# Expert biases in 128-column matmuls from three bf16 rows, output row numbers on GpSimd

## The chip, the cores and the metric

The kernel runs on one core of a Trainium2 chip. The metric is the device time of one execution in microseconds (us). The median of three runs of the kernel before is 906.95 us (905.25 to 909.27).

## The reference, cut to what matters

The program passes x (32 sequences, 256 positions, 128 features) through four layers with residuals: a small graph network, a recurrent layer of 256 steps, a graph convolution, and a mixture of eight experts. The change is in the last one:

```
logits = xn @ Wr + br                      # xn: layer norm of x
top_vals, top_idx = top_k(logits, 2); w = softmax(top_vals)
y = 0
for e in range(8):
    h = gelu(xn @ W1[e] + b1[e])           # 128 -> 256
    y = y + (h @ W2[e] + b2[e]) * w_full[..., e]     # 256 -> 128
x = x + y
```

There are 8192 tokens. Each has a pair of experts out of 28.

## The kernel before, in words

The stages follow one another. The first graph network runs to about 80 us, the recurrence (`four_groups`, 32 groups of 8 steps) to about 550 us. Then comes the graph convolution with the routing (`aggregate`, `project`, `score`, `places` on TensorE, `rows`, `route`, `assign` on VectorE, `normalise` on ScalarE), over 8 blocks F of 1024 tokens. GpSimd sends each block's rows to the DRAM tensor `xs_d`, sorted by pair of experts, with 8 indirect DMAs (`send`, 64 in all). From about 679 us on, the kernel works through 91 pages of 128 sorted rows. All tokens of a page have the same pair (va, vb).

A page t is one row tile `Xp` (features, normalised features, two weights of the experts, token number). On TensorE the page is `page_transpose(t+1)` (L916, one fp32 transpose of 128 columns), `layer1(t)`, `layer2(t-2)`, and `addresses(t+1)`, in which the sequencer works out the addresses of the page's operands; every fourth page it also loads register values from `off_i` (`load_offsets`), 12 for four pages. `layer1` is one bias matmul (L951, 512 columns) and 12 f16 matmuls of 128 columns (L956, L957, L958, four of each). `layer2` is one bias matmul (L967, 256 columns) and 12 f16 matmuls (L971 to L973). ScalarE evacuates the transpose, and makes `Gl` (gelu) and `ghi`. VectorE makes `xT`'s lower part, `glo`, and the combination: `ra` (L1554), `out_i` (L1555, the token number of each row, or a number out of bounds for a row that is not this page's), `outb` (L1557). GpSimd scatters `outb` by `out_i` to the output (L647). SP loads the pages, with `XR` = 7 buffers.

The biases are kept as three bf16 parts whose sum is the fp32 value. Before, all 16 half vectors of b1 (8 experts, two halves) lie in 48 rows (`b1T`), and those of b2 in `b2T`. A selector of ones and zeros (`sel1`, `sel2`, 48 rows, from constants) picks the rows of a pair, so that one matmul with a contraction over 48 rows adds all biases of the page:

```
mm(h[:].rearrange("p (i n) -> p i n", n=P), b1T[:], bc(sel1[:, bass.ds(vs, 4)].unsqueeze(2), [NK, 4, P]), start=True, ...)
mm(y[:, 0:2 * P].rearrange("p (j d) -> p j d", d=P), bc(sel2[:, bass.ds(vs, 1)], [NK, P]), b2T[:], start=True, ...)
```

These operands are prepared on GpSimd in `biases(part)`, 12 parts, one in each of the groups G = 10 to 21 of the recurrence. The biases' source `bb` comes in 9 small DMAs on SP early on. The first four groups of the recurrence also hold 16 fp32 matmuls (L800) that work out beta's share of the bias in `NK` rows.

Order on the engines is that of the program. SP's queue: loads, then for each group G of the recurrence the stores of `x2s` and `ys` and the load of the adjacency, then the convolution's loads, then the pages. GpSimd's queue: setup, recurrence work, 64 row DMAs with `norm_scale` (L626) between them, then 91 scatters.

Of the kernel before, what the change touches and what calls it, by code (L numbers as in the profile page):

```python
# [27 lines left out]
P = 128  # L28
# [27 lines left out]
NK = 48  # L56
# [19 lines left out]
K_M3 = K_TAB + 3 * NQ  # L76
K_J2 = K_M3 + 3
K_SEL = K_J2 + 2
K_TOK = K_SEL + E * E * 8
# [21 lines left out]
def build(nc, io):  # L101
    x_in, adj_in, out = io["x"], io["adj"], io["out"]

    with ExitStack() as ctx:
# [14 lines left out]

        xs_d = nc.dram_tensor("xs_d", (NQ * REG, ROW), F32, kind="Internal").ap()  # L120
# [9 lines left out]
        sel1, sel2 = sb("sel1", [NK, E * E * 4], BF16), sb("sel2", [NK, E * E * 4], BF16)  # L130
        b1T, b2T = sb("b1T", [NK, P], BF16), sb("b2T", [NK, 2, P], BF16)
        bb, bbr = sb("bb", [NK, 2 * P]), sb("bbr", [NK, 2 * P])
# [108 lines left out]
        def ring(name, n, shape, dt=F32):  # L241
# [28 lines left out]
        row_i, off_i = sb("row_i", [1, NPG], I32), sb("off_i", [1, NPG, 3], I32)  # L270
        combo = sb("combo", [1, NPG])
# [32 lines left out]
        (ht_ps, hts_ready, c_ps, x3_ready, m_aggr, rs_ready, nb_ready, xh_ready, xhT_ps, xnT_ready, tok_ready,  # L304
# [5 lines left out]
            "tok_ready", "logits_ps", "brg_ps", "brg_ready", "dif_ready", "th_ready", "oneh_ready", "rank_ps", "rank_read",  # L310
# [34 lines left out]
        def _(sp):  # L345
# [21 lines left out]
            for i in range(3):  # L367
                sp.dma_start(bb[16 * i:16 * i + 16, 0:P], io["L1_ffn_b1"].rearrange("e (c h) -> (e c) h", c=2)).then_inc(ld_bias, 16)
                for j in range(2):
                    sp.dma_start(bb[16 * i + 8 * j:16 * i + 8 * j + 8, P:], io["L1_ffn_b2"]).then_inc(ld_bias, 16)  # L370
# [11 lines left out]
            with sp.Fori(0, NGRP // 2 - 1) as it:  # L382
                for k in range(2):
                    group(it * 2 + k, k, True)
            for k in range(2):
                group(NGRP - 2 + k, k, False)
# [43 lines left out]
        def _(pool):  # L430
# [56 lines left out]
            tp.memset(zrow[:], 0.0)  # L487
            link(tp.memset(betak[:], 0.0))
# [5 lines left out]
            tp.tensor_copy(betak[:].rearrange("p (k x) -> p k x", x=NK + 1)[:, :, 0:33:16], bc(beta.unsqueeze(1), [P, 16, 3])).then_inc(beta_ready, 1)  # L494
# [68 lines left out]
            def biases(part):  # L563

                ts = tp.tensor_scalar
                m3 = lambda j: kons[0:NK, K_M3 + j:K_M3 + j + 1]
                if part == 0:
                    pool.wait_ge(ld_bias, 16 * 9)
# [6 lines left out]
                if part in (2, 3):  # L575
                    link(pw(bb[:], bb[:], bp[part - 2][:], ALU.subtract))
                    link(tp.tensor_copy(bp[part - 1][:], bb[:]))
                if part == 4:
                    pool.wait_ge(ld_kons, 16)
                    link(ts(bb[:], bp[0][:], m3(0), None, ALU.mult))  # L580
                if part in (5, 7):
                    link(ts(bbr[:], bp[part // 2 - 1][:], m3(part // 2 - 1), None, ALU.mult))
                if part in (6, 8):
                    link(pw(bb[:], bb[:], bbr[:], ALU.add))
                if part == 9:
                    link(tp.tensor_copy(sel1[:], kons[0:NK, K_SEL:K_SEL + E * E * 4]))
                    link(tp.tensor_copy(sel2[:], kons[0:NK, K_SEL + E * E * 4:K_TOK]))
                if part == 10:
                    link(tp.tensor_copy(b1T[:], bb[:, 0:P]))
                    link(ts(b2T[:, 0, :], bb[:, P:], kons[0:NK, K_J2:K_J2 + 1], None, ALU.mult))  # L590
                if part == 11:
                    ts(b2T[:, 1, :], bb[:, P:], kons[0:NK, K_J2 + 1:K_J2 + 2], None, ALU.mult).then_inc(biases_ready, 1)

            def prepare(G):

                if G == 2:
                    fold_squares()
                if 5 <= G < 10:
                    powers(G - 5)
                if 10 <= G < 22:  # L600
                    biases(G - 10)
# [26 lines left out]
            def send(F, half):  # L628

                if half == 0:  # L630
                    pool.wait_ge(slot_ready, F + 1)
                    pool.wait_ge(xh_ready, 2 * F + 2)
                    pool.wait_ge(tok_ready, F + 1)
# [6 lines left out]
            for F in range(NF):  # L640
# [3 lines left out]
                send(F, 1)  # L644
            for t in range(PAGES):
                pool.wait_ge(out_ready, t + 1)
# [5 lines left out]
        def _(pe):  # L652
# [97 lines left out]
            def four_groups(it, once):  # L750

                for q4 in range(4):
                    G, k = it * 4 + q4, q4 % 2
                    for s in range(STEPS):
# [39 lines left out]
                        if once and s in (0, 1, 2):  # L794
# [3 lines left out]
                            for n in ((0,), (1,), (2, 3))[s]:  # L798
                                n += 4 * q4
                                m = mm(beta_b[0:NK, 0:P], betak[:, n * NK:(n + 1) * NK], wst[:, n // 2, (n % 2) * P:(n % 2 + 1) * P],  # L800
# [117 lines left out]
            def load_offsets(t):  # L918
# [3 lines left out]
                    off_i[0:1, t:t + n, 0:3].rearrange("o t k -> o (t k)"), engines=[mybir.EngineType.PE], min_val=0, max_val=(E - 1) * P,  # L922
                    skip_runtime_bounds_check_because="offsets of experts and of their selectors come from a table of constants")
                for i in range(n):
                    va, vb, vs = values[3 * i:3 * i + 3]
                    offs[t + i] = va, vb, nc.s_assert_within(vs, 0, (E * E - 1) * 4,
                                                             skip_runtime_bounds_check_because="the number of a pair out of 64, times the width of its selector")

            def addresses(t):
# [3 lines left out]
                va, vb, _ = offs[t]  # L933
                lowered = nc.tensor.lower_ap
                for v in (va, vb):
                    for c in range(2):
                        for k in range(2):
                            lowered(w1[c][k][:, bass.ds(v, P)], for_matmul_weights=True)
                for v in (va, vb):
# [3 lines left out]
                lowered(sel1[:, bass.ds(offs[t][2], 4)])  # L943
                lowered(bc(sel2[:, bass.ds(offs[t][2], 1)], [NK, P]), for_matmul_weights=True)

            def layer1(t):
# [3 lines left out]
                va, vb, vs = offs[t]  # L950
# [10 lines left out]
            def layer2(t):  # L961
# [3 lines left out]
                va, vb, vs = offs[t]  # L965
# [12 lines left out]
            pe.wait_ge(biases_ready, 1)  # L978
# [15 lines left out]
        def _(act):  # L994
# [56 lines left out]
            def four_groups(it, once):  # L1051
                for q4 in range(4):
                    G, k = it * 4 + q4, q4 % 2
                    for s in range(STEPS):
# [25 lines left out]
                        if once and q4 < 3 and s in (3, 4, 5):  # L1080
# [6 lines left out]
                            else:  # L1087
                                act.wait_ge(prep_ready, 1)
                                act.wait_ge(ld_bias, 16 * 9)
# [20 lines left out]
            def normalise(F):  # L1110
# [3 lines left out]
                for i in range(NT):  # L1114
                    a = av(tile[:, i, P:2 * P], tile[:, i, 0:P], ACT.Identity, scale=rs_m[k][:, i:i + 1], bias=nb_m[k][:, i:i + 1])
                    if i % 4 == 3:
                        a.then_inc(xh_ready, 1)
                av(tile[:, :, 2 * P + 2:], bc(kons[:, K_TOK + NT * F:K_TOK + NT * (F + 1)].unsqueeze(2), [P, NT, 2]), ACT.Copy).then_inc(tok_ready, 1)
# [67 lines left out]
        def _(dve):  # L1186
# [342 lines left out]
            v.tensor_copy(off_i[:, :, 0:2], spread[0:1, 1:3, :].rearrange("p k t -> p t k"))  # L1529
            v.tensor_copy(combo[:], spread[0:1, 2, :])  # L1530
            link(v.tensor_scalar(low_ok[:], spread[:, 3, :], pi, None, ALU.is_le))
            v.scalar_tensor_tensor(out=valid[:], in0=spread[:, 4, :], scalar=pi, in1=low_ok[:], op0=ALU.is_gt, op1=ALU.mult)
            link(v.scalar_tensor_tensor(out=combo[:], in0=spread[0:1, 1, :], scalar=float(E), in1=combo[:], op0=ALU.mult, op1=ALU.add))
            v.tensor_scalar(off_i[:, :, 2], combo[:], 4.0 / P, None, ALU.mult).then_inc(table_ready, 1)
# [13 lines left out]
            def combine(t):  # L1548
# [6 lines left out]
                v.tensor_scalar(out_i[t % 4][:], x[:, 2 * P + 2:2 * P + 3], valid[:, t:t + 1], float(SKIP), ALU.mult, ALU.add)  # L1555
# [14 lines left out]
def constants():  # L1570
# [20 lines left out]
    chosen = np.zeros((2, P, E, E, 4), np.float32)  # L1591
    for part in range(3):
        for i in range(16):
            row = 16 * part + i
            k[row, K_M3 + part] = 1
            k[row, K_J2 + i // 8] = 1
            chosen[0, row, i // 2, :, i % 2] = 1
            chosen[0, row, :, i // 2, 2 + i % 2] = 1
            if i // 8 == 0:
                chosen[1, row, i % 8, :, 0] = 1  # L1600
            else:
                chosen[1, row, :, i % 8, 0] = 1
    k[:, K_SEL:K_TOK] = chosen.transpose(1, 0, 2, 3, 4).reshape(P, -1)
# [25 lines left out]
```

## Time and profile before

| | us |
|---|---|
| median of three runs | 906.95 |
| profiled execution | 906.43 |
| its span, first to last instruction | 904.6 |
| PE busy (of the span) | 738.6 (82%) |
| DVE busy | 619.0 (68%) |
| ACT busy | 435.2 (48%) |
| POOL busy | 300.9 (33%) |

PE is TensorE's matmul side and PEld its weight loads, DVE VectorE, ACT ScalarE, POOL GpSimd, SP the engine that issues most DMAs. A matmul's time in the profile is from its start to its end in a pipeline, so a group's mean is not its share of the engine. What a matmul costs in a stream is the distance between its start and that of the next. PEclk is the granted clock of TensorE, 1.00 being 2.4 GHz and 0.50 being 1.2 GHz.

### The profile page before, as it was taken

To read this page: it belongs to the slowest core of one execution; us is meant where nothing else is said; L and a number is where in the kernel's file an instruction comes from. 1 tells how busy PE (TensorE), PEld (TensorE's weight loads), DVE (VectorE), ACT (ScalarE), POOL (GpSimd) and SP (SyncE) were. 2 spreads that over 40 slices of the span, in tenths; PEclk is the share of its full clock that TensorE was granted. 3 is DMA by queue.
4 is the path that set the end of the run, shared out by engine and by line. 5 is a ranking of instruction groups with operands and counts; after the bars stand their busy time and mean duration, and the time that the engine had idled before them with its cause. 6 is when DMAs were issued, how large, how long until landed. Compare 5 with 4: busy or idle time off the path is not lost.

```text
span 904.6 us, 23497 instructions
## 1 busy us (share of the span) xinstructions
PE 738.6 (82%) x7614; PEld 495.9 (55%) x7614; DVE 619.0 (68%) x3016; ACT 435.2 (48%) x1587; POOL 300.9 (33%) x467
## 2 busy tenths in 40 slices
PE   0995988788887878888888886898628999999994
PEld 0774555454444544454454554776515777777772
DVE  6334777777777777777777773798754777777773
ACT  1113554544444444444445441556405666767672
POOL 5600121232222212222111121288871444444443
PEclk9996555555555555555555555999657999999997
DMA  5990110111101011111101113465222333233320
GB/s 138 181 287 16 31 43 30 42 36 41 41 29 41 29 41 35 41 31 38 41 29 43 32 29 122 154 201 197 88 102 67 83 82 89 85 88 85 89 72 1
DMA packets 78703, 66.69 MB, mean 74 GB/s; under 512 B 8542, under 2 KB 75365, under 8 KB 78613
## 3 DMA queue, kind: packets, MB, share of 16 engines
q1 hardware_dynamic: 71011, 52.65, 21.6%
q0 software_dynamic: 5984, 12.74, 4.0%
q8 instruction: 35, 0.57, 0.3%
q10 hardware_dynamic: 1642, 0.49, 0.2%
q14 instruction: 31, 0.25, 0.1%
HBM read 40.28 MB, written 27.32 MB: 75 GB/s over the span
## 4 chain that ended last, share of the span: by engine, by line
PE 43%; DVE 22%; ACT 15%; POOL 9%; issue 8%; DMA 1%; SPq 0%; DVEq 0%; POOLq 0%; ACTq 0%
PE pb L760 10%; DVE pb L1384 7%; POOL xs_d L635 7%; ACT tanh_c L1062 5%; DVE h L1386 5%; ACT GC L1058 4%; PE pb L956 3%; PE pb L951 3%; PE pb L971 3%; ACT S L1060 3%; PE pb L792 2%; PE pb L958 2%; PE pb L957 2%; PE pb L972 2%; PE pb L973 2%
## 5 line engine op out<-in xcount | busy, mean ns | idle before, releaser
L760 PEld LDWEIGHTS pb<-h,vp 128*128 128x128 bf16 x3840 | 141.8, 106 | 193.8 <-DVE h L1386 185.6
L760 PE MATMUL pb<-h,vp 128*128 128x32 f16 x3840 | 171.6, 190 | 57.0 <-DVE h L1386 40.9
L647 POOL DMA_INDIRECT out<-outb,out_i x91 | 89.1, 979 | 129.7 <-DVE outb L1557 126.4
L1058 ACT ACTIVATE GC<-pb 128x32 f32<-128x32 f32 x256 | 51.2, 200 | 145.0 <-PE pb L760 145.0
L738 PE MATMUL pb<-xbuf,us 128*128 128x256 f32 x198 | 117.4, 698 | 0.0
L1545 DVE SCALAR_TENSOR_TENSOR glo<-Gl,pw,ghi 128x512 f16<-128x512 f32 x91 | 68.4, 752 | 64.5 <-ACT ghi L1175 64.5
L1384 DVE TENSOR_TENSOR_SCAN pb<-S,GC 128x64 f32<-128x64 f32 x256 | 77.0, 301 | 41.5 <-ACT S L1060 27.5
L1062 ACT ACTIVATE tanh_c<-pb 128x32 f32<-128x32 f32 x256 | 50.6, 198 | 94.1 <-DVE pb L1384 94.1
L1386 DVE SCALAR_TENSOR_TENSOR h<-S,tanh_c 128x32 f16<-128x32 f32 x256 | 49.2, 192 | 67.5 <-ACT tanh_c L1062 67.5
L1169 ACT ACTIVATE Gl<-pb,pw 128x512 f32<-128x512 f32 x91 | 62.6, 687 | 59.3 <-PE pb L958 59.3
L635 POOL DMA_INDIRECT xs_d<-stg,slot x64 | 62.6, 979 | 25.7 <-issue 18.5
L605 POOL TENSOR_TENSOR dinv<-degs,mhalf 128x2 f32<-128x2 f32 x32 | 22.2, 695 | 141.1 <-DVE degs L1339 141.1
L956 PE MATMUL pb<-xT,w 128*128 128x128 f16 x364 | 68.1, 224 | 0.0
L958 PE MATMUL pb<-xT,w 128*128 128x128 f16 x364 | 67.2, 222 | 0.0
L957 PE MATMUL pb<-xT,w 128*128 128x128 f16 x364 | 67.2, 222 | 0.0
L971 PE MATMUL pb<-w,ghi 128*128 x364 | 67.1, 223 | 0.0
L1175 ACT ACTIVATE ghi<-Gl,pw 128x512 f16<-128x512 f32 x91 | 65.7, 722 | 3.0
L972 PE MATMUL pb<-w,ghi 128*128 x364 | 66.2, 220 | 0.0
L973 PE MATMUL pb<-w,glo 128*128 x364 | 66.2, 220 | 0.0
L610 POOL TENSOR_TENSOR ve_x<-mv_x,eps 128x2 f32<-128x2 f32 x32 | 6.3, 196 | 169.4 <-DVE mv_x L1373 169.4
L1060 ACT ACTIVATE S<-pb 128x64 f32<-128x64 f32 x256 | 58.4, 228 | 0.0
L1389 DVE TENSOR_TENSOR h<-hs,h 128x32 f16<-128x32 f32 x256 | 51.7, 202 | 8.9
(314 smaller groups left out, 1655.3 us busy)
## 6 DMA issues: line engine op xcount, KB each, us to landing
Xp<-xs_d SPq DMA_DIRECT2D x91, 130.0 KB, 2.1
adjn<-in_adj SPq DMA_DIRECT2D x32, 256.0 KB, 2.6
x_d<-x2s SPq DMA_DIRECT2D x33, 128.0 KB, 1.8
y_d<-ys SPq DMA_DIRECT2D x33, 128.0 KB, 1.8
yr<-y_d SPq DMA_DIRECT2D x16, 256.0 KB, 3.8
x2r<-x_d SPq DMA_DIRECT2D x16, 256.0 KB, 5.4
X<-in_x SPq DMA_DIRECT2D x4, 912.0 KB, 16.3
xs_d<-zrow SPq DMA_DIRECT2D x1, 3640.0 KB, 13.2
```

Of the source, the lines that this page charges most:

```text
L635: pool.indirect_dma_start(xs_d, bass.IndirectOffsetOnAxis(slot[F % NBUF][:, i:i + 1], 0), stg[F % NBUF][:, i, :], None).then_inc(rows_sent ...
L647: pool.indirect_dma_start(out_rows, bass.IndirectOffsetOnAxis(out_i[t % 4][:, 0:1], 0), outb[t % 4][:], None, bounds_check=B * T - 1, oob_ ...
L738: mm(o, us[:, q, :], xbuf[:], start=False, stop=False, skip_group_check=True)
L760: return mm(o, vp[p][:, q, :], h[:], start=False, stop=True, skip_group_check=True)
L956: mm(o, w1[c][0][:, bass.ds(v, P)], x[:, 0:P], start=False, stop=False, skip_group_check=True)
L957: mm(o, w1[c][0][:, bass.ds(v, P)], x[:, P:], start=False, stop=False, skip_group_check=True)
L971: mm(o, gh[:, 2 * j + c, :], w2[c][0][:, bass.ds(v, P)], start=False, stop=False, skip_group_check=True)
L1058: av(GC[:, :, 0], g_bank[k][:, cols], ACT.Tanh, scale=1 / SC)
L1060: av(S[:, :, :, 1], io_v[k][:, :, cols], ACT.Sigmoid, scale=1 / SC).then_inc(gates_ready, 1)
L1062: av(tanh_c[:], CC[:, :, 1], ACT.Tanh).then_inc(tanh_ready, 1)
L1384: v.tensor_tensor_scan(scan_flat(CC), scan_flat(S[:, 0]), scan_flat(GC[:]), 0.0, ALU.mult, ALU.add).then_inc(cell_ready, 1)
L1386: v.scalar_tensor_tensor(out=h1[:], in0=S[:, 1, :, 1], scalar=SC, in1=tanh_c[:], op0=ALU.mult, op1=ALU.mult).then_inc(h1_ready, 1)
```

## The change

- `layer1`: the 512-column bias matmul goes. Each of the four blocks of 128 columns gets its own bias matmul from three rows: weights `b1t[c][:, va or vb]` (3x128), moving operand ones (3x128).
- `layer2`: the 256-column bias matmul goes. Each of the two blocks gets one: weights ones (3x128), moving `b2t[:, va or vb]`.
- The parts are put into this layout by DMAs: `bp[i]` to `bias_d` in DRAM (3), back to `b1t` and `b2t` (3), on SP between the stores of group 29 and of group 30 of the recurrence. `NK` falls from 48 to 16, the loads of `bb` from 9 to 3, `biases(part)` from 12 parts to 4. The selectors and their constants go.
- Register values for four pages fall from 12 to 8. Operands with an address from a register rise from 10 to 14 in a page.
- `out_i` is made by GpSimd in its own queue before each scatter, with waits for the page's load and for the scatter four pages earlier; SP also waits for it (`index_ready`) before it loads into the same `Xp` buffer.
- In `normalise`, the copy of the token numbers (L1118) moves from the end to between the first and the second four tiles, and its semaphore `tok_ready` goes.
- The page table on DVE loses three small instructions on `combo`.

```
-NK = 48
+NK = 16
...
+            sp.wait_ge(biases_ready, 1)
+            for i in range(3):
+                sp.dma_start(bias_d[i], bp[i][:]).then_inc(ld_bias, 16)
+            sp.wait_ge(ld_bias, 16 * 6)
+            for c in range(2):
+                sp.dma_start(b1t[c][:].rearrange("p (e h) -> p e h", h=P), bias_d[:, E * c:E * c + E, 0:P]).then_inc(ld_bias, 16)
+            sp.dma_start(b2t[:].rearrange("p (e h) -> p e h", h=P), bias_d[:, 0:E, P:]).then_inc(ld_bias, 16)
...
                 if t >= XR:
+                    sp.wait_ge(index_ready, t - XR + 1)
                     sp.wait_ge(out_ready, t - XR + 1)
...
             for t in range(PAGES):
+                pool.wait_ge(page_loaded[t % XR], 16 * (t // XR + 1))
+                if t >= 4:
+                    pool.wait_ge(out_stored[t % 4], 16 * (t // 4))
+                tp.tensor_scalar(out_i[t % 4][:], Xp[t % XR][:, 2 * P + 2:2 * P + 3], valid[:, t:t + 1], float(SKIP), ALU.mult, ALU.add).then_inc(index_ready, 1)
+                pool.wait_ge(index_ready, t + 1)
                 pool.wait_ge(out_ready, t + 1)
...
-                mm(h[:].rearrange("p (i n) -> p i n", n=P), b1T[:], bc(sel1[:, bass.ds(vs, 4)].unsqueeze(2), [NK, 4, P]),
-                   start=True, stop=False, skip_group_check=True)
                 for j, v in enumerate((va, vb)):
                     for c in range(2):
                         o = h[:, (2 * j + c) * P:(2 * j + c + 1) * P]
+                        mm(o, b1t[c][:, bass.ds(v, P)], ones3[:, 0:P], start=(j == 0 and c == 0), stop=False, skip_group_check=True)
...
-                mm(y[:, 0:2 * P].rearrange("p (j d) -> p j d", d=P), bc(sel2[:, bass.ds(vs, 1)], [NK, P]), b2T[:], start=True, stop=False, skip_group_check=True)
                 for j, v in enumerate((va, vb)):
                     o = y[:, j * P:(j + 1) * P]
+                    mm(o, ones3[:, 0:P], b2t[:, bass.ds(v, P)], start=(j == 0), stop=False, skip_group_check=True)
```

## Rows read from the trace of the kernel before

**Rows 1.** Windows: us, then PE, PEld, DVE, ACT, POOL busy, PEclk, DMA share, GB/s.

```profile
600.00:630.00 30.00, 26.10 (x157) 20.32 (x155) 25.82 (x164) 17.66 (x46) 24.23 (x23) 1.00 0.64 205
720.00:760.00 40.00, 39.94 (x478) 28.86 (x474) 28.04 (x88) 27.68 (x54) 17.62 (x18) 1.00 0.31 86
```

**Rows 2.** The chain that ended last from 560 us on: start, us, what.

```profile
584.47 1.25 POOL xs_d L635
...
675.82 2.47 DMA xs_d<-stg,slot
```

**Rows 3.** PE's timeline over a page: start, us, what.

```profile
779.89 0.22 PE L958 MATMUL pb<-xT,w 128*128 128x128 f16 x1
780.04 0.28 PE L967 MATMUL pb<-b2T,sel 48*128 48x256 bf16 x1
780.25 0.23 PE L971 MATMUL pb<-w,ghi 128*128 x1
...
780.88 0.22 PE L973 MATMUL pb<-w,glo 128*128 x1
780.93 0.28 PE L916 MATMUL pb<-const,Xp 128*128 128x128 f32 x1
781.15 0.39 PE L951 MATMUL pb<-sel,b1T 48*128 x1
781.47 0.23 PE L956 MATMUL pb<-xT,w 128*128 128x128 f16 x1
...
782.24 0.28 PE L967 MATMUL pb<-b2T,sel 48*128 48x256 bf16 x1
...
784.66 0.28 PE L967 MATMUL pb<-b2T,sel 48*128 48x256 bf16 x1
```

**Rows 4.** PEld's timeline in the same page.

```profile
781.48 0.10 PEld L957 LDWEIGHTS pb<-xT,w 128*128 x1
781.53 0.10 PEld L958 LDWEIGHTS pb<-xT,w 128*128 x1
```

**Rows 5.** PE's timeline in the convolution stage.

```profile
592.71 0.27 PE L871 MATMUL pb<-earlier,onesh 128*128 128x224 f16 x1
592.91 0.38 PE L837 MATMUL pb<-brow,ones 3*128 3x512 bf16 x1
593.23 1.16 PE L840 MATMUL pb<-gnn_wT,hts 128*128 128x128 f32 x8
...
595.63 0.60 PE L849 MATMUL pb<-const,stg 128*128 128x128 f32 x4
```

**Rows 6.** PE's timeline in the recurrence, at the lower clock.

```profile
83.94 0.42 PE L734 MATMUL pb<-ones,brow 3*128 3x256 bf16 x1
84.29 0.80 PE L738 MATMUL pb<-xbuf,us 128*128 128x256 f32 x1
```

**Rows 7.** Waits of the weight loads over the whole run: total us, times, longest.

```profile
PEld pb L956 <- issue: 21.2, 91, 0.4
PEld pb L916 <- issue: 4.0, 22, 0.3
PEld pb L840 <- issue: 3.6, 16, 0.2
```

**Rows 8.** Groups on GpSimd by form: busy, mean ns; idle before.

```profile
L647 POOL DMA_INDIRECT out<-outb,out_i x91 | 89.1, 979 | 129.7 <-DVE outb L1557 126.4 <-issue 3.3
L543 POOL TENSOR_SCALAR pw<-pw 128x1 f32<-128x1 f32 x1 | 0.4, 357 | 0.1
```

**Rows 9.** SP's queue at the end of the recurrence.

```profile
519.41 0.40 SPq L380 DMA_DIRECT2D adjn<-in_adj  x1
524.78 0.38 SPq L375 DMA_DIRECT2D x_d<-x2s  x1
```

**Rows 10.** Groups from 560 to 690 us and from 690 to 890 us: busy, mean ns.

```profile
L1118 ACT ACTIVATE stg<-kons 128x16 f32<-128x16 f32 x8 | 1.6, 201 | 0.0
...
L1555 DVE TENSOR_SCALAR out_i<-Xp,valid 128x1 uint32<-128x1 f32 x88 | 17.9, 203 | 0.0
```

More of the change, by code:

```diff
@@ L75 @@
 K_TAB = K_BASE + NQ
[L76 to L79, printed above, removed]
+K_TOK = K_TAB + 3 * NQ
 K_PI = K_TOK + B * T // P
@@ L117, in build @@
         y_d = nc.dram_tensor("y_d", ((NGRP + 1) * STEPS * B, D), F32, kind="Internal").ap()
+        bias_d = nc.dram_tensor("bias_d", (3, NK, 2 * P), BF16, kind="Internal").ap()
         xs_d = nc.dram_tensor("xs_d", (NQ * REG, ROW), F32, kind="Internal").ap()
@@ L129, in build @@
         w2 = [[sb(f"w2_{c}{k}", [P, E * P], F16) for k in range(2)] for c in range(2)]
-        sel1, sel2 = sb("sel1", [NK, E * E * 4], BF16), sb("sel2", [NK, E * E * 4], BF16)
-        b1T, b2T = sb("b1T", [NK, P], BF16), sb("b2T", [NK, 2, P], BF16)
-        bb, bbr = sb("bb", [NK, 2 * P]), sb("bbr", [NK, 2 * P])
+        b1t = [sb(f"b1t{c}", [3, E * P], BF16) for c in range(2)]
+        b2t = sb("b2t", [3, E * P], BF16)
+        bb = sb("bb", [NK, 2 * P])
         bp = [sb(f"bp{i}", [NK, 2 * P], BF16) for i in range(3)]
@@ L366, in _ @@
             sp.wait_ge(prep_ready, 1)
[L367 to L370, printed above, removed]
+            for c in range(2):
+                sp.dma_start(bb[E * c:E * c + E, 0:P], io["L1_ffn_b1"][:, c * P:(c + 1) * P]).then_inc(ld_bias, 16)
+            sp.dma_start(bb[0:E, P:], io["L1_ffn_b2"]).then_inc(ld_bias, 16)
             sp.dma_start(xs_d.rearrange("(q r) w -> r q w", r=REG)[0:P], zrow[:].unsqueeze(1).to_broadcast([P, NQ, ROW])).then_inc(rows_zeroed, 16)
@@ L384, in _ @@
                     group(it * 2 + k, k, True)
+            sp.wait_ge(biases_ready, 1)
+            for i in range(3):
+                sp.dma_start(bias_d[i], bp[i][:]).then_inc(ld_bias, 16)
+            sp.wait_ge(ld_bias, 16 * 6)
+            for c in range(2):
+                sp.dma_start(b1t[c][:].rearrange("p (e h) -> p e h", h=P), bias_d[:, E * c:E * c + E, 0:P]).then_inc(ld_bias, 16)
+            sp.dma_start(b2t[:].rearrange("p (e h) -> p e h", h=P), bias_d[:, 0:E, P:]).then_inc(ld_bias, 16)
             for k in range(2):
@@ L487, in _ @@
             tp.memset(zrow[:], 0.0)
+            tp.memset(bb[:], 0.0)
             link(tp.memset(betak[:], 0.0))
@@ L565, in biases @@
                 ts = tp.tensor_scalar
-                m3 = lambda j: kons[0:NK, K_M3 + j:K_M3 + j + 1]
                 if part == 0:
-                    pool.wait_ge(ld_bias, 16 * 9)
+                    pool.wait_ge(ld_bias, 16 * 3)
                     pool.wait_ge(bsum_ready, 1)
@@ L574, in biases @@
                     link(tp.tensor_copy(bp[0][:], bb[:]))
[L575 to L592, printed above, removed]
+                if part == 2:
+                    link(pw(bb[:], bb[:], bp[0][:], ALU.subtract))
+                    link(tp.tensor_copy(bp[1][:], bb[:]))
+                if part == 3:
+                    link(pw(bb[:], bb[:], bp[1][:], ALU.subtract))
+                    tp.tensor_copy(bp[2][:], bb[:]).then_inc(biases_ready, 1)
             def prepare(G):
@@ L599, in prepare @@
                     powers(G - 5)
-                if 10 <= G < 22:
+                if 10 <= G < 14:
                     biases(G - 10)
@@ L921, in load_offsets @@
                 _, values = nc.values_load_multi_w_load_instructions(
-                    off_i[0:1, t:t + n, 0:3].rearrange("o t k -> o (t k)"), engines=[mybir.EngineType.PE], min_val=0, max_val=(E - 1) * P,
+                    off_i[0:1, t:t + n, 0:2].rearrange("o t k -> o (t k)"), engines=[mybir.EngineType.PE], min_val=0, max_val=(E - 1) * P,
                     skip_runtime_bounds_check_because="offsets of experts and of their selectors come from a table of constants")
                 for i in range(n):
-                    va, vb, vs = values[3 * i:3 * i + 3]
-                    offs[t + i] = va, vb, nc.s_assert_within(vs, 0, (E * E - 1) * 4,
-                                                             skip_runtime_bounds_check_because="the number of a pair out of 64, times the width of its selector")
+                    offs[t + i] = values[2 * i], values[2 * i + 1]
             def addresses(t):
@@ L932, in addresses @@
                     load_offsets(t)
-                va, vb, _ = offs[t]
+                va, vb = offs[t]
                 lowered = nc.tensor.lower_ap
@@ L938, in addresses @@
                             lowered(w1[c][k][:, bass.ds(v, P)], for_matmul_weights=True)
+                    for c in range(2):
+                        lowered(b1t[c][:, bass.ds(v, P)], for_matmul_weights=True)
                 for v in (va, vb):
@@ L942, in addresses @@
                             lowered(w2[c][k][:, bass.ds(v, P)])
-                lowered(sel1[:, bass.ds(offs[t][2], 4)])
-                lowered(bc(sel2[:, bass.ds(offs[t][2], 1)], [NK, P]), for_matmul_weights=True)
+                    lowered(b2t[:, bass.ds(v, P)])
             def layer1(t):
@@ L977, in _ @@
             pe.wait_ge(wlo_ready, E)
-            pe.wait_ge(biases_ready, 1)
+            pe.wait_ge(ld_bias, 16 * 9)
             addresses(0)
@@ L1088, in four_groups @@
                                 act.wait_ge(prep_ready, 1)
[L1089 removed]
+                                act.wait_ge(ld_bias, 16 * 3)
                                 a = av(squared[0:NK, 0:P], bb[:, 0:P], ACT.Square, accum_out=folded[0:NK, 3:4])
@@ L1115, in normalise @@
                     a = av(tile[:, i, P:2 * P], tile[:, i, 0:P], ACT.Identity, scale=rs_m[k][:, i:i + 1], bias=nb_m[k][:, i:i + 1])
-                    if i % 4 == 3:
+                    if i == 3:
                         a.then_inc(xh_ready, 1)
-                av(tile[:, :, 2 * P + 2:], bc(kons[:, K_TOK + NT * F:K_TOK + NT * (F + 1)].unsqueeze(2), [P, NT, 2]), ACT.Copy).then_inc(tok_ready, 1)
+                        av(tile[:, :, 2 * P + 2:], bc(kons[:, K_TOK + NT * F:K_TOK + NT * (F + 1)].unsqueeze(2), [P, NT, 2]), ACT.Copy)
+                a.then_inc(xh_ready, 1)
             def normed_evacuate(f):
@@ L1528, in _ @@
             v.tensor_copy(row_i[:], spread[0:1, 0, :])
-            v.tensor_copy(off_i[:, :, 0:2], spread[0:1, 1:3, :].rearrange("p k t -> p t k"))
-            v.tensor_copy(combo[:], spread[0:1, 2, :])
+            v.tensor_copy(off_i[:], spread[0:1, 1:3, :].rearrange("p k t -> p t k"))
             link(v.tensor_scalar(low_ok[:], spread[:, 3, :], pi, None, ALU.is_le))
-            v.scalar_tensor_tensor(out=valid[:], in0=spread[:, 4, :], scalar=pi, in1=low_ok[:], op0=ALU.is_gt, op1=ALU.mult)
-            link(v.scalar_tensor_tensor(out=combo[:], in0=spread[0:1, 1, :], scalar=float(E), in1=combo[:], op0=ALU.mult, op1=ALU.add))
-            v.tensor_scalar(off_i[:, :, 2], combo[:], 4.0 / P, None, ALU.mult).then_inc(table_ready, 1)
+            v.scalar_tensor_tensor(out=valid[:], in0=spread[:, 4, :], scalar=pi, in1=low_ok[:], op0=ALU.is_gt, op1=ALU.mult).then_inc(table_ready, 1)
             dve.wait_ge(table_ready, 1)
@@ L1590, in constants @@
     k[:, K_TAB:K_TAB + 3 * NQ] = np.diff(values, axis=1, append=values[:, -1:]).reshape(-1)
[L1591 to L1603, printed above, removed]
     k[:, K_TOK:K_TOK + B * T // P] = np.arange(B * T).reshape(-1, P).T - SKIP
```

18 lines of the change are left out of this document (8 added, 10 removed).

## The prediction

> **What bounds the kernel now.** I read the windows first. In the pages TensorE is busy 39.94 of 40 us at clock 1.00, VectorE 28.04, ScalarE 27.68, GpSimd 17.62 [rows 1]. The reader is to see one full engine and three with a quarter of the time or more to spare. Then the chain that ended last: before the pages it runs over GpSimd's 64 row DMAs, from 584.47 us until the last one's landing from 675.82 us on [rows 2], and no instruction on TensorE that this change touches lies on it there. So the change is worth what it does to TensorE's time per page, times 91 pages.
>
> Then PE's timeline of one page [rows 3]. A page lasts from L967 at 780.04 to L967 at 782.24, 2.20 us. Every fourth, in which register values are loaded, takes 2.42 (782.24 to 784.66). The weight loads of neighbouring f16 matmuls start 0.05 to 0.06 us apart (781.48, 781.53) [rows 4], which is what 128 columns take at 2.4 GHz (128 / 2400 = 0.053 us). So the weight load is hidden behind the matmul ahead. Then I looked for starts that lie further apart than the columns explain:
>
> - L958 to L967: 0.15 for 128 columns, 0.10 too much (entering the 48-row matmul).
> - L967 to L971: 0.21 for 256 columns (0.107), 0.10 too much (leaving it).
> - L916 to L951: 0.22. A transpose of this form takes 0.11 in a stream of four (L849: 0.60 in all, 0.27 of it the last one's duration) [rows 3, 5]. 0.11 too much.
> - L951 to L956: 0.32 for 512 columns (0.213), 0.11 too much.
> - L973 to L916, from f16 to fp32 with 128 rows on both sides: 0.05, nothing too much.
>
> All five are in [rows 3]. The four gaps are 0.42 us of a 2.20 us page: 24 x 0.056 + 0.11 + 0.213 + 0.107 + 0.42 = 2.19, so nothing else is in it. They sit where the contraction goes between 128 rows and few rows, and nowhere else. The waits show the same: the first L956 load of each page stood idle 21.2 us in 91 times, 0.23 each, for nothing but issue [rows 7].
>
> **The change part by part.**
>
> Bias matmuls. The columns stay the same: 4 x 128 for 512 and 2 x 128 for 256. What changes is the number of islands of few rows between matmuls of 128 rows: from 2 to 6, so from 4 crossings to 12. Is a crossing as dear with 3 rows, in bf16, with plain operands? The trace has it twice. In the convolution L871 (224 columns, 0.093 us) to the 3-row L837 takes 0.20, 0.11 too much, and L837 (512 columns, 0.213) to L840 takes 0.32, again 0.11 too much [rows 5]; L840's load waits 3.6 us in 16 times for issue [rows 7]. In the recurrence, at 1.2 GHz, the 3-row L734 (256 columns, 0.213 us, last of three) with neither operand broadcast is followed by L738 after 0.35, 0.14 too much [rows 6]. Unrounded, the entry from an f16 matmul costs 0.15 - 0.056 = 0.094, that from the transpose 0.11, and an exit 0.105 (mean of 0.103 and 0.107). After the change five entries of a page are of the first kind: 5 x 0.094 + 0.11 + 6 x 0.105 = 1.21 us, less the 0.41 of before: +0.80 us a page, or 0.10 for each of 8 more crossings; x 91 = 72.8 us. With 0.09 and 0.11 as bounds of a crossing it is 65.5 and 80.1. The matmul ahead of the crossing into L967 has 128 columns, so a short one does not hide it.
>
> A rule of the Trainium skill bears on this. "TensorEngine Tiling (Array Packing)", section "Key Properties", says that changing the tiling mode drains the engine, and up to 32, up to 64 and 128 rows are different modes there. By that rule each of the 12 crossings costs, as the rows have it. "TensorE: Matmul & The Clock Gate", section "Step-by-step: what each phase is for", says that weight loads are pulled ahead of running matmuls when they go to the background buffer. By that alone no crossing would cost anything, which is the first rival below.
>
> Register values and addresses on TensorE's sequencer. Pages with a load are 0.22 us longer [rows 3], 22 times (L916 waits for issue 4.0 us in 22 times [rows 7]), 4.8 us in all. With 8 values for 12 I take a third off, 1.6 us; the bounds are 0 and 4.8, since a slower page may hide all of it. Four more addresses a page stand against it. In three pages of four, addresses leave no gap ahead of L916 (0.05) [rows 3], so I put them at nothing; their cover is the queue of matmuls already issued, which grows.
>
> `out_i` on GpSimd. The nearest rows for 128x1 are 0.36 us on GpSimd [rows 8] and 0.20 us on VectorE [rows 10]. GpSimd then has 0.98 [rows 8] + 0.36 = 1.34 us of work in a page; with issue gaps I put it at 1.7, an estimate, against 2.2 us. Its own waits are for a page loaded long ago and a scatter of four pages ago. Queued behind them is only the scatter, which waits for `out_ready` anyway. SP's new wait is for an index older than the output it already waits for, as the scatter's order is index first. VectorE gains 0.20 us a page it does not need. On the path it counts once, in the tail: about -0.1 us. I take -0.1; the bounds are -0.2 and +0.4 (the index on the path of the last page).
>
> Preparation. The 8 parts of `biases` that go lie in recurrence groups where GpSimd waits for VectorE: nothing. The six new DMAs on SP come after the adjacency load at 519.41 and ahead of the store at 524.78 [rows 9]; at 0.4 us each to issue [rows 9] and 2.5 us to land between the two threes, as the last row DMA takes [rows 2], they need about 4.9 of the 5.4 us free, and behind them is queued the store of `x2s`, which nobody wants until a group later. Without that cover it would be 1 us. TensorE's wait for them is over 150 us before the pages. The page table's three small instructions end before the last row DMA does [rows 2]: nothing. The copy of token numbers, 0.20 us [rows 10], now stands before the second half of `normalise`. In block 0 that is on the path to the first row DMA: +0.2. Later blocks queue behind GpSimd. The fp32 matmuls L800 keep their columns; 32 fewer weight columns save between 0 and 1 us, I take -0.3.
>
> Sum: 72.8 - 1.6 - 0.1 + 0.2 - 0.3 = +71.0 us. The profiled execution took 906.43 us (span 904.6), half a microsecond under the median of 906.95. 906.4 + 71.0 = 977.4; I say 977.
>
> **The rivals.**
>
> The gaps belong to the large or broadcast operands, not to the few rows (this ends faster). Each bias matmul of before has an operand with stride zero (L951, L967, L837), and none has after. Then all four gaps go: 0.42 us a page, 38 us, and with the loads 40: 867 us. GpSimd at 1.7 us and the others below 1.6 would just let a page of 1.8 us through. Against it: the plain L734 has its gap at the exit [rows 6], and weights and moving operand take turns in being the broadcast one while the gap stays [rows 3]. It decides as soon as a crossing with plain operands costs under 0.035 us (12 x 0.035 = 0.42, what the four cost now). 6 in 100.
>
> Half of it: the short 3-row stream shares one drain for entry and exit, so that an island costs 0.10. 6 islands cost 0.6 where 2 cost 0.42: +0.2 us a page, +16 us, with the small terms 921; halfway to the forecast 949. For it: all islands of the trace are 256 columns or longer, none has 128. Against it: the entry at L967 does not feel the length. 6 in 100, 1 of them within 0.5%.
>
> The clock falls. The drains leave TensorE's array idle between columns. At 1.2 GHz a page would be 24 x 0.107 + 0.213 + 0.64 + 12 x 0.14 = 5.1 us, +2.8 us, for all pages +255 us; for a tenth of the pages, 25 us, 1003 us. Against it: between 600 and 630 us TensorE is busy only 26.10 of 30 us and the clock stays at 1.00 [rows 1]. 5 in 100.
>
> GpSimd or its waits become the bound, which needs 3.0 us a page where 1.7 is worked out; 0.1 us above that is 9 us, 986 us. 2 in 100.
>
> **How the numbers follow.** The forecast has 81 in 100. Its own range, from the bounds of its terms, is 906.4 + 65.5 - 4.8 - 1 = 966 to 906.4 + 80.1 + 1 = 988. I widen to 958 and 994 to take in a part of the half case and of a clock that dips for a few pages. A measurement here tells 0.5% from no change. Slower by over 0.5%: 81 + 5 (half) + 5 + 2 = 93. Within: 1. Faster: 6.
>
> **What would show it.** In the changed profile, L951 and L967 are replaced by two groups with three rows, x364 and x182. The mean page is 3.0 to 3.1 us. Each start after a 3-row matmul, and each 3-row start after f16, lies 0.15 to 0.16 us after the one before. The weight loads idle for issue in all four blocks. PEclk stays 1.00, VectorE's busy time in 40 us falls from 28 to about 19 and GpSimd's idle time before the scatter grows. The time up to the first page is within 2 us of before. Wrong it would be if 3-row loads start during the matmul ahead (rival one), if only one side of an island shows a gap (rival two), or if PEclk is below 1.00 in the pages.

## The result: 24% slower, with TensorE's clock at its lower level in all pages

The changed kernel takes 1128.17 us (median of 8 runs, 1125.96 to 1129.03), the kernel before in the same runs 907.71 us. The ratio is 1.2424 (95% interval 1.2405 to 1.2443). The prediction was 977 us, with a range up to 994.

From the page of the profiled execution (1127.56 us, span 1125.7): the busy times, and PEclk in 40 slices of 28 us:

```profile
PE 960.1 (85%) x7978; PEld 600.2 (53%) x7978; DVE 613.8 (55%) x2922; ACT 444.9 (40%) x1587; POOL 322.0 (29%) x549
...
PEclk9975555555555555555589955555555555555555
```

After the convolution stage (the slices 8, 9, 9 in the middle of the row) the clock never comes back. Before the change it was 1.00 in the pages [rows 1]. Windows of the changed kernel, with the columns of [rows 1]:

```profile
660.00:680.00 20.00, 2.60 (x5) 0.71 (x5) 10.18 (x60) 0.21 (x1) 12.94 (x14) 0.50 0.26 94
680.00:700.00 20.00, 18.17 (x111) 10.16 (x112) 5.61 (x14) 8.36 (x15) 2.06 (x4) 0.50 0.21 58
800.00:840.00 40.00, 40.00 (x264) 24.09 (x263) 13.22 (x34) 14.89 (x27) 10.65 (x17) 0.50 0.15 41
```

TensorE waits for the last row DMAs (2.60 us busy of 20), is at 0.50 when the first page comes, and stays there, though it is busy all the time. The kernel before meets the same wait and gets out of it. Its windows over the same stretch:

```profile
682.67:690.00 7.33, 7.17 (x48) 4.92 (x49) 2.20 (x5) 5.25 (x10) 0.00 (x0) 0.50 0.17 49
690.00:700.00 10.00, 9.98 (x119) 7.41 (x117) 6.38 (x20) 6.68 (x13) 2.96 (x3) 0.96 0.20 55
```

PE's timeline of one page of the changed kernel, which answers to [rows 3]:

```profile
901.03 0.42 PE L913 MATMUL pb<-const,Xp 128*128 128x128 f32 x1
901.38 0.28 PE L950 MATMUL pb<-ones,b1t 3*128 3x128 bf16 x1
901.59 0.29 PE L951 MATMUL pb<-xT,w 128*128 128x128 f16 x1
901.67 0.31 PE L952 MATMUL pb<-xT,w 128*128 128x128 f16 x1
901.78 0.31 PE L953 MATMUL pb<-xT,w 128*128 128x128 f16 x1
902.02 0.28 PE L950 MATMUL pb<-ones,b1t 3*128 3x128 bf16 x1
...
905.76 0.42 PE L913 MATMUL pb<-const,Xp 128*128 128x128 f32 x1
```

A page takes 905.76 - 901.03 = 4.73 us, against 2.25 on average before. 128 columns take 0.107 us here (901.67 to 901.78). L953 to the next L950 is 0.24, so entering costs 0.13 too much; L950 to L951 is 0.21, so leaving costs 0.10. The gaps stand on both sides of all six islands, as forecast. The first page starts at the same time in both kernels: its first layer at 682.78 us (before: 682.67). So everything is lost in the pages: 91 x 2.48 = 226 us, less a few us for the kernel before's own stretch at 0.50. 221 were measured between the two profiled executions.

### The profile page after: what moved, and what is told of

The parts are those of the page before. It is cut to its first block, busy times and chain, and to the rows that moved or that the text cites. A ratio compares the mean times of both kernels' runs of the same rounds, so it can differ in the third digit from the quotient of the medians.

```text
span 1125.7 us, 24467 instructions
## 1 busy us (share of the span) xinstructions
PE 960.1 (85%) x7978; PEld 600.2 (53%) x7978; DVE 613.8 (55%) x2922; ACT 444.9 (40%) x1587; POOL 322.0 (29%) x549
## 4 chain that ended last, share of the span: by engine, by line
PE 54%; DVE 17%; ACT 12%; issue 7%; POOL 7%; DMA 1%; SPq 0%; DVEq 0%; POOLq 0%; ACTq 0%
PE pb L757 8%; PE pb L951 7%; PE pb L950 7%; DVE pb L1380 6%; POOL xs_d L626 5%; PE pb L966 5%; ACT tanh_c L1057 4%; DVE h L1382 4%; PE pb L953 3%; PE pb L952 3%; PE pb L964 3%; PE pb L968 3%; PE pb L967 3%; ACT GC L1053 3%; ACT S L1055 2%
## 5 line engine op out<-in xcount | busy, mean ns | idle before, releaser
L644 POOL DMA_INDIRECT out<-outb,out_i x91 | 91.9, 1010 | 314.8 <-DVE outb L1549 301.0
L953 PE MATMUL pb<-xT,w 128*128 128x128 f16 x364 | 114.3, 314 | 0.0
L968 PE MATMUL pb<-w,glo 128*128 x364 | 114.3, 314 | 0.0
L967 PE MATMUL pb<-w,ghi 128*128 x364 | 114.3, 314 | 0.0
L952 PE MATMUL pb<-xT,w 128*128 128x128 f16 x364 | 114.3, 314 | 0.0
L966 PE MATMUL pb<-w,ghi 128*128 x364 | 109.2, 300 | 0.0
L951 PE MATMUL pb<-xT,w 128*128 128x128 f16 x364 | 104.2, 286 | 0.0
L950 PE MATMUL pb<-ones,b1t 3*128 3x128 bf16 x364 | 102.9, 283 | 0.2 <-DVE xT L1532 0.2
L950 PEld LDWEIGHTS pb<-ones,b1t 3*128 x364 | 35.7, 98 | 74.3 <-issue 73.8
L951 PEld LDWEIGHTS pb<-xT,w 128*128 x364 | 37.2, 102 | 42.6
```

What stands on the lines that cost most here:

```text
L950: mm(o, b1t[c][:, bass.ds(v, P)], ones3[:, 0:P], start=(j == 0 and c == 0), stop=False, skip_group_check=True)
L952: mm(o, w1[c][0][:, bass.ds(v, P)], x[:, P:], start=False, stop=False, skip_group_check=True)
L953: m = mm(o, w1[c][1][:, bass.ds(v, P)], x[:, 0:P], start=False, stop=True, skip_group_check=True)
L966: mm(o, gh[:, 2 * j + c, :], w2[c][0][:, bass.ds(v, P)], start=False, stop=False, skip_group_check=True)
L967: mm(o, gh[:, 2 * j + c, :], w2[c][1][:, bass.ds(v, P)], start=False, stop=False, skip_group_check=True)
L968: m = mm(o, gl[:, 2 * j + c, :], w2[c][0][:, bass.ds(v, P)], start=False, stop=(c == 1), skip_group_check=True)
```

## The experiments

Theory 1 says that a crossing between few rows and 128 rows costs 0.10 us, and that 12 of them in a page also keep the clock down. Theory 2 puts it on the three rows, as too little work in a matmul.

**grouped.** The same instructions in another order. The kernel as changed has each bias matmul ahead of its block; this one:

```
+                for j, v in enumerate((va, vb)):
+                    for c in range(2):
+                        mm(h[:, (2 * j + c) * P:(2 * j + c + 1) * P], b1t[c][:, bass.ds(v, P)], ones3[:, 0:P], start=(j == 0 and c == 0), ...)
                 for j, v in enumerate((va, vb)):
                     for c in range(2):
                         o = h[:, (2 * j + c) * P:(2 * j + c + 1) * P]
-                        mm(o, b1t[c][:, bass.ds(v, P)], ones3[:, 0:P], start=(j == 0 and c == 0), ...)
```

The same in `layer2`.

> The changed kernel with its bias matmuls moved together: the four of three rows at the head of the first layer, the two at the head of the second. Same instructions, 4 crossings between few rows and 128 rows a page instead of 12. Theory 1 (the crossings leave the array idle so much that the clock isn't released): the pages run at 1.00 as before the change, a page takes about 2.2 us, 905 to 910 us in all. Theory 2 (matmuls of three rows, whatever their order, hold the clock down): clock 0.50, a page of 24 x 0.107 + 0.213 + 0.64 + 4 x 0.12 = 3.9 us, about 1055 us.

Measured: 905.43 us, ratio 0.9986 (0.997 to 1.0002). The whole loss is gone. PE's timeline (the profiled execution was the slowest of the 11, 912.66 us; its clock came up late, at about 702 us):

```profile
782.09 0.28 PE L913 MATMUL pb<-const,Xp 128*128 128x128 f32 x1
782.30 0.39 PE L949 MATMUL pb<-ones,b1t 3*128 3x128 bf16 x4
782.63 0.23 PE L953 MATMUL pb<-xT,w 128*128 128x128 f16 x1
...
784.30 0.28 PE L913 MATMUL pb<-const,Xp 128*128 128x128 f32 x1
```

The four take 0.33 us from the first one's start to L953's, where the one of 512 columns took 0.32 [rows 3]: between one 3-row matmul and the next there is no gap. The page is 2.21 us. Theory 2 falls.

**rows128.** No crossing at all: `b1t`, `b2t` and the ones get 128 rows, with zeros in rows 3 to 127 of `b1t` and `b2t`. The order of the change stays.

```
-        b1t = [sb(f"b1t{c}", [3, E * P], BF16) for c in range(2)]
+        b1t = [sb(f"b1t{c}", [P, E * P], BF16) for c in range(2)]
```

> The changed kernel with the operands of its six bias matmuls widened to 128 rows, of which 125 are zero in one operand: no crossing at all, order and columns as in the changed kernel. Theory 1 (crossings): clock 1.00, no gaps, a page of 30 x 0.056 + 0.11 = 1.8 us, about 870 us, if no other engine binds at 1.8 us. Theory 2 (little arithmetic in the bias matmuls holds the clock down): the zeros change nothing, clock 0.50, a page of 30 x 0.107 + 0.213 = 3.4 us, about 1015 us.

Measured: 900.67 us, ratio 0.9915 (0.9893 to 0.9936). The clock was 1.00 from about 688 us on and the gaps were gone; but the page took 2.15 us on average (40 x 31 / 576, from 800 to 840 us) instead of 1.8. GpSimd's timeline shows a new bound, the idle time before in brackets:

```profile
781.48 0.29 POOL L646 TENSOR_SCALAR out_i<-Xp,valid 128x1 uint32<-128x1 f32 x1
782.56 1.01 POOL L649 DMA_INDIRECT out<-outb,out_i  x1 [0.79 <-POOL out_i L646]
783.59 0.29 POOL L646 TENSOR_SCALAR out_i<-Xp,valid 128x1 uint32<-128x1 f32 x1
```

Its cycle is 783.59 - 781.48 = 2.11 us: 0.29 for the index, 0.79 until the scatter that waits for it begins, 1.01 for the scatter. The six bias matmuls are still bf16 between f16 ones, so the gaps don't come from the change of number format.

**split48.** The kernel before, its two bias matmuls cut into six in the places of the change, with 48-row selectors.

```
+                        mm(o, b1T[:], bc(sel1[:, bass.ds(vs + (2 * j + c), 1)], [NK, P]), start=(j == 0 and c == 0), ...)
```

> The kernel before with its two bias matmuls cut into six of 128 columns in the places that the change gives them, but with the selectors of 48 rows. Theory 1 (crossings, whatever the rows): 12 crossings, clock 0.50 in the pages, 4.7 us a page, about 1128 us. Theory 3 (three rows in islands are too little work, 48 are enough, or the changed dtype or layout matter): clock 1.00, 3.0 us a page, about 980 us.

Measured: 1130.25 us in one run. A window of it:

```profile
800.00:850.00 50.00, 50.00 (x328) 30.08 (x326) 15.97 (x50) 18.15 (x32) 10.61 (x11) 0.50 0.15 43
```

So three rows instead of 48, the layout, the DMAs that build it and the GpSimd part of the change are not needed for the loss. Cutting the matmul and spreading the parts is enough.

**pairs.** Bias matmuls of the first layer two by two, 8 crossings.

> The changed kernel with the bias matmuls of the first layer two by two, one pair per expert: 8 crossings a page. The crossings' own cost is 0.10 us each at 1.00. If 8 crossings still allow clock 1.00, a page takes 2.6 us and the time is 905 + 91 x 0.4 = 941 us; if not, 4.3 us and about 1090 us. Theory 1 leaves open which; a theory in which the number of three-row matmuls counts and not the crossings says as in the run with them grouped, 1.00.

Measured: 1087.64 us in one run, clock 0.50 in all pages:

```profile
800.00:850.00 50.00, 50.00 (x363) 33.13 (x362) 17.47 (x46) 19.75 (x35) 15.59 (x24) 0.50 0.17 47
```

The page has 31 matmuls, so it takes 50 x 31 / 363 = 4.27 us. 8 crossings a page are too many as well.

**warm.** Does the order lose the clock, or does it only not get it? 44 f16 matmuls that nobody reads, in the wait for the first page:

```
+            for i in range(44):
+                mm(PB[5][:], trih[:], w1[0][0][:, 0:4 * P], start=True, stop=True, skip_group_check=True)
```

> The changed kernel with 44 f16 matmuls of 512 columns on TensorE between the page table and the first page, whose result nobody reads, so that the first page begins at clock 1.00. Theory 1a (the sequence with 12 crossings can't hold the clock): it falls back to 0.50 within the first pages and the time is that of the changed kernel plus 0 to 5 us, 1128 to 1135 us. Theory 1b (it can hold the clock and only doesn't raise it from the lower level): the clock stays at 1.00, a page takes 3.0 us, 975 to 985 us.

Measured: 1127.59 us in one run. Its windows:

```profile
684.00:686.00 2.00, 1.56 (x15) 0.99 (x16) 0.49 (x2) 1.44 (x2) 0.00 (x0) 1.00 0.00 0
688.00:690.00 2.00, 1.43 (x13) 0.71 (x11) 1.11 (x3) 1.57 (x3) 0.00 (x0) 0.85 0.00 0
690.00:692.00 2.00, 2.00 (x16) 1.18 (x15) 0.53 (x2) 0.83 (x2) 0.00 (x0) 0.50 0.00 0
```

The clock fell at about 689.4 us. That looked like theory 1a, that 12 crossings can't hold it. But TensorE also stood idle twice in these first pages, for VectorE's `xT`:

```profile
684.44 0.23 PE L950 MATMUL pb<-ones,b1t 3*128 3x128 bf16 x1 [0.65 <-DVE xT L1534]
688.75 0.23 PE L950 MATMUL pb<-ones,b1t 3*128 3x128 bf16 x1 [0.57 <-DVE xT L1534]
```

**switch.** Both orders in one kernel, `inside` being the order of the change:

```
+                inside = 30 <= t < 60
```

> One kernel with both orders: bias matmuls of three rows together for pages 0 to 29 and from 60 on (4 crossings a page), as in the change for pages 30 to 59 (12 crossings). Theory 1 (12 crossings a page can't hold the clock even in a full stream): PEclk 1.00 up to page 29 with 2.2 us a page, then one short stretch at 3.0 us, then 0.50 with 4.7 us until page 60, and 1.00 again some 10 to 20 us later; about 905 + 30 x 2.5 = 980 us. Rival (the clock only failed to rise, or fell in the run with the warm start because of its waits): 1.00 throughout, 3.0 us a page in the middle, about 905 + 30 x 0.8 = 929 us.

Measured: 930.12 us in one run. Theory 1 had 980 us; its rival had 929 and was right to about a microsecond. Windows from before, within and after pages 30 to 59:

```profile
720.00:740.00 20.00, 19.97 (x281) 15.90 (x279) 13.89 (x37) 14.13 (x27) 12.57 (x18) 1.00 0.31 84
780.00:800.00 20.00, 20.00 (x206) 13.17 (x205) 10.35 (x26) 10.35 (x21) 11.42 (x14) 1.00 0.25 70
880.00:900.00 20.00, 20.00 (x284) 16.11 (x282) 14.12 (x37) 14.15 (x27) 12.62 (x18) 1.00 0.29 75
```

And PE's timeline within them, the change's own order at 1.00:

```profile
782.12 0.22 PE L961 MATMUL pb<-xT,w 128*128 128x128 f16 x1
782.27 0.23 PE L972 MATMUL pb<-b2t,ones 3*128 x1
782.43 0.23 PE L981 MATMUL pb<-w,ghi 128*128 x1
...
785.30 0.23 PE L972 MATMUL pb<-b2t,ones 3*128 x1
```

0.15 in, 0.16 out, and a page of 785.30 - 782.27 = 3.03 us. Theory 1a falls. What is left is theory 4: the order of the change keeps the clock if it has it, and doesn't raise it from 0.50.

**lead.** The order of the change from page 20 on (`inside = t >= 20`).

> The changed kernel, only that the bias matmuls of the first 20 pages stand together; pages 20 to 90 are the change as it is. Theory 4 (with 12 crossings a page TensorE holds the clock 1.00 if it has it, but doesn't get it from 0.50): 1.00 to the end, 3.0 us a page for 71 pages, 905 + 71 x 0.8 = 962 us. Rival (the clock held in the middle 30 pages of the run with both orders only because that stretch was short): it falls later, well above 970 us.

Measured: 961.87 us, ratio 1.0616 (1.0589 to 1.0643). 962 had been expected.

**late_group.** The reverse (`inside = t < 30`).

> The reverse: the change as it is for pages 0 to 29, bias matmuls together from page 30 on. Theory 4: 0.50 and 4.7 us a page for 30 pages, then 1.00 some 5 to 20 us after page 30; 905 + 30 x 2.5 = 980 us, and up to 10 us more for the rise. Rival (the clock is lost for the whole page stage once its start is missed): 0.50 to the end, 30 x 4.7 + 61 x 3.9 = 379 us of pages, about 1070 us.

Measured: 985.43 us in one run. The windows:

```profile
800.00:820.00 20.00, 20.00 (x134) 12.14 (x135) 7.00 (x18) 7.11 (x14) 5.20 (x8) 0.50 0.14 40
820.00:840.00 20.00, 20.00 (x186) 15.41 (x184) 8.61 (x23) 9.38 (x18) 6.85 (x10) 0.61 0.17 49
840.00:860.00 20.00, 20.00 (x281) 16.10 (x280) 14.28 (x36) 14.08 (x28) 12.00 (x17) 1.00 0.31 83
```

For 137 us the clock doesn't rise under the order of the change. The grouped pages begin at 819.45 us, and at 836 us it is at 1.00. PE is busy 20.00 of 20 us in all three rows: the busy share doesn't tell the two orders apart. The same trace shows a fall in the grouped order too: TensorE stood idle for 1.17 us before a transpose at 926.24 us, waiting for a page's load, and the clock was 0.50 from about 928 to 931 us. Here it came back within some 3.4 us; in warm, after its fall under the order of the change, it stayed at 0.50 for the remaining 436 us.

**bridge.** As warm, and 6 more unread matmuls ahead of `layer1` of pages 0 to 4, where TensorE had stood idle. The bias matmuls are the change's own in all 91 pages.

```
+                for i in range(6 if t < 5 else 0):
+                    mm(PB[5][:], trih[:], w1[0][0][:, 0:4 * P], start=True, stop=True, skip_group_check=True)
                 layer1(t)
```

> The run with the warm start, and 6 more unread f16 matmuls of 512 columns ahead of the first layer of each of pages 0 to 4, where TensorE stood idle 0.65 and 0.57 us in that run. Bias matmuls are the change's own, 12 crossings in every page. Theory 4 (the order of the change holds the clock 1.00 in a full stream; the warm start lost it in the two idle stretches): 1.00 to the end, 905 + 91 x 0.8 = 978 us, plus some 2 to 5 us for the added matmuls. Rival (it needs pages of the other order ahead of it): the clock falls again, 1128 to 1135 us.

Measured: 984.53 us, ratio 1.0867 (1.0837 to 1.0897). Windows:

```profile
682.00:700.00 18.00, 18.00 (x132) 9.60 (x130) 3.95 (x10) 6.98 (x13) 1.38 (x3) 1.00 0.20 55
720.00:760.00 40.00, 40.00 (x411) 26.22 (x408) 20.43 (x53) 21.01 (x41) 21.50 (x27) 1.00 0.23 63
900.00:950.00 50.00, 50.00 (x514) 32.85 (x512) 25.94 (x68) 25.67 (x49) 26.42 (x33) 1.00 0.22 59
```

This is the change at full clock, 144 us faster than without the 74 matmuls whose results are thrown away. 30 of them, of 512 columns, are 30 x 0.213 = 6.4 us; 984.5 - 6.4 = 978.1 us. That this meets the 977 of the forecast to a microsecond is partly chance. The other 44 run from 674.12 to 685.60 us and hold up the first page, whose first layer starts at 687.04 us (before: 682.67), only 1.3 us of that for the six ahead of page 0. And bridge doesn't have the kernel before's 3 to 4 us of loss at 0.50. The two work against each other; what is firm is the page of 40 x 31 / 411 = 3.02 us.

**index_only.** The kernel before with only the GpSimd part and the earlier copy of the token numbers.

```
+                tp.tensor_scalar(out_i[t % 4][:], Xp[t % XR][:, 2 * P + 2:2 * P + 3], valid[:, t:t + 1], float(SKIP), ALU.mult, ALU.add).then_inc(index_ready, 1)
+                pool.wait_ge(index_ready, t + 1)
```

> The kernel before with only the GpSimd part of the change: the output row numbers on GpSimd with its waits, SP's added wait, and the earlier copy of the token numbers. Both theories put all of the loss on TensorE's bias matmuls: 905 to 909 us, no change. If the move to GpSimd mattered, it would show as a longer page here.

Measured: 910.67 us, ratio 1.0039 (1.002 to 1.0058): a small loss, where none was expected. SP now waits for the index before it reuses a page buffer. Who waited between 700 and 880 us (engine, for whom: total us, times, longest):

```profile
POOL out L653 <- POOL out_i L650: 36.5, 46, 0.8
PEld pb L922 <- DMA Xp<-xs_d: 1.8, 4, 0.5
```

Between 690 and 880 us PE starts 2247 matmuls, in the kernel before 2275, which is about one page of 27. That GpSimd's cycle of 2.1 us is too near the page's 2.2 us is argued from these rows; no run takes SP's new wait out alone. The larger part of the loss lies at the end, 3.6 of the 4.9 us between the two profiled executions. Before the change the last three scatters start at 892.02, 893.30 and 894.58 us, 1.28 apart; here the last ones start at 894.94, 897.34 and 899.46, since each has its index and the wait for it ahead of it. From the start of TensorE's last matmul to the end of the span it is 16.7 us, before 13.1.

**rows128_dve** and **ahead.** Faster versions from what was found. The first takes rows128 and leaves `out_i` on VectorE.

> The kernel with bias operands of 128 rows, and the output row numbers back on VectorE. With them on GpSimd that engine's cycle of 2.1 us (index 0.29, wait 0.79, scatter 1.01) bound the page. Theory: TensorE bounds again at 30 x 0.056 + 0.11 = 1.8 us a page, 868 to 875 us, a version faster than both. Rival: another engine or the page loads bind near 2.1 us and it stays at 895 to 901 us.

Measured: 893.58 us, ratio 0.9842 (0.9823 to 0.9861). Better, but the rival held in part: a page took 40 x 31 / 593 = 2.09 us, TensorE waiting for `xT` (L948):

```profile
781.39 0.23 PE L948 MATMUL pb<-onesb,b1t 128*128 128x128 bf16 x1 [0.35 <-DVE xT L1530]
```

The second moves the transpose, its evacuation and `page_lower` one page earlier in the three queues:

```
             for t in range(PAGES):
-                if t + 1 < PAGES:
-                    page_lower(t + 1)
+                if t + 2 < PAGES:
+                    page_lower(t + 2)
                 gelu_lower(t)
```

> Bias operands of 128 rows, row numbers on VectorE, and in addition the transpose of a page, its evacuation and its lower part one page earlier in the queues of TensorE, ScalarE and VectorE. Theory: the page of 2.09 us is set by a loop over ScalarE and VectorE, in which TensorE waits for xT; with the transpose a page earlier TensorE binds at 1.8 us, 870 us. Rival: GpSimd's scatter or the loads of pages bind above 2 us, 890 to 894 us as without it.

Measured: 878.76 us, ratio 0.9698 (0.9675 to 0.972), 3% faster than the kernel before. A window:

```profile
800.00:840.00 40.00, 38.87 (x642) 36.85 (x640) 33.58 (x104) 30.59 (x63) 25.84 (x21) 1.00 0.36 100
```

The page is 40 x 31 / 642 = 1.93 us. What holds the last 0.1 us was not looked into.

## Why the prediction was wrong

**The direction and the crossings were right.** The four gaps of the page, their place, and 0.10 us for each of 8 more: +0.80 us a page. At clock 1.00 the runs show that: 3.03 us a page in switch, lead and bridge, against 2.20 for a page without a register load and 2.25 on average before. 984.5 us for the whole of bridge, with 74 added matmuls, fits too. That the cause is the change between few and 128 rows, and not a large or broadcast operand (the first rival), follows from grouped (plain operands and small matmuls, gaps only at the ends of each group), split48 (48 rows, gaps as dear: 0.25 us in and 0.22 out at the lower clock, with three rows 0.24 and 0.21) and rows128 (128 rows, none). The half case falls too: 0.15 in and 0.16 out around a matmul of 128 columns.

**The step that failed is the clock.** The sum had no term for it: the prediction said "PEclk stays 1.00" and gave the other case 5 in 100, with a price of 255 us if it held for all pages. It did hold for all pages: PEclk was 0.50 in every one, and that cost 155 us. The argument against it was the window from 600 to 630 us, busy 26.10 of 30 us at 1.00 [rows 1]. That row is of a stage with other matmuls and other gaps, and it shows at most that a clock already at 1.00 is kept. The question that counts was another one: the page stage begins at 0.50, after the wait for the row DMAs, so what does its own order do to get out of it? The kernel before needs some 8 us for that (682.67 to about 691 us), late_group 16 us at 4 crossings, and with 8 or 12 it never happened in some 400 us: not in any of the ten executions of the changed kernel (mean clock 0.567 to 0.571 in each), nor in pairs, split48 and, after its fall, warm, one execution each. The trace of before had this window to ask it of:

```profile
660.00:680.00 20.00, 2.60 (x5) 0.71 (x5) 10.58 (x61) 0.21 (x1) 12.81 (x14) 0.50 0.26 94
```

The runs show that the crossings keep the clock from rising. Whether they do it by the time that TensorE stands without columns or by something else in a crossing, they don't show.

**The sum, as it came out.** Crossings at full clock: a page of 3.03 for 2.25 us, 91 x 0.78 = 71 us. The same page at the lower clock: 4.73 for 3.03 us, 91 x 1.70 = 155 us. Less what the kernel before also loses in its first 8 us at 0.50, some 3 to 4 us (an estimate: 8 us at 3.9 us a page, by the sum in grouped's expectation, hold 2 pages, which take 4.5 us at 1.00): 222 us, measured 221. The rival's own page was 5.1 us where 4.73 was measured: it had 0.14 for every crossing, and they take 0.13 in and 0.10 out, with the next f16 start 0.03 early.

**The register values** were put at -1.6 us, a third of 4.8. At clock 1.00 nearly all of the 4.8 went: in switch the pages with a load take 3.03 or 3.04 us like the others, in grouped 2.24 where the others take 2.21. That is why the average page grew by 0.78 and not by 0.83. (By the code, the operands with an address from a register are 18 before and 22 after, not 10 and 14; the four more cost nothing that shows.)

**GpSimd's part** was put at -0.1 us with 1.7 us for its cycle, and at most +0.4 in the tail. The cycle is 2.1 us, because 0.79 us pass between an index and a scatter on the same engine that waits for it, a term that the sum didn't have; and it counts in each of the last scatters, not once. Alone the part costs 0.39%, or about 3.5 us. In the changed kernel the page of 4.73 us hides it: from the start of TensorE's last matmul to the end it is 12.9 us, before 13.1. At clock 1.00 it would not have been hidden: in bridge it is 15.0.

**The preparation** cost nothing that shows: the first layer of the first page starts 0.1 us later. A microsecond either way could not be told, since kernels with the same preparation start it between 681.31 us (lead) and 683.75 us (switch).

## What to carry to other kernels

A matmul with a contraction over few rows between matmuls of 128 rows costs its columns and about 0.2 us more (0.15 in and 0.16 out in switch, 0.11 of it for 128 columns), so put such matmuls side by side, or pad their operands with zero rows to 128: same columns, no gap (rows128). Before adding gaps to a stage, look at the granted clock at its start. If TensorE comes out of a wait at the lower clock, ask whether the stage's own order raises it again, since one that would hold the higher clock to the end may never reach it (lead and bridge against the changed kernel); a PE row that is 100% busy says nothing on that. And an index made on the engine that issues the scatter puts its completion wait, 0.79 us here, into that engine's cycle and into the tail.

## What I had not expected of the hardware

- Two levels of the clock under the same instructions. Pages in the order of the change ran at 1.00 for 71 pages after 20 grouped ones (lead) and for all 91 when they were entered at 1.00 without idle stretches (bridge), and at 0.50 for 91 pages when entered at 0.50. In warm, entered at 1.00 but with idle stretches of 0.65 and 0.57 us, they fell back. bridge fills these and also adds dense matmuls in the same places; which of the two holds the clock was not separated. That an idle stretch can be enough shows in late_group, where the clock fell after 1.17 us of idling in grouped pages.
- The gaps themselves cost 71 us; that the clock stayed at 0.50 cost 155 us more.
- The time to get from 0.50 to 1.00 with 4 crossings differed between runs. From the first layer of the first page it was about 4 us in switch (683.75 to 688), 8 in the kernel before, 14 in lead (681.31 to 695) and 20 in the profiled execution of grouped (682.40 to 702), and in late_group about 16 us from the first grouped page. At 3.86 us a page (grouped, 690.41 to 694.27) instead of 2.2, 12 us more at 0.50 cost some 5 us (an estimate), which is most of what the profiled execution of grouped lies above its median. The cause of the spread was not looked into.
